# A four-layer graph network on one core: messages put straight into their second order, and the GpSimd adds of two node passes given up

## The chip, the core and the metric

The kernel runs on one core of a Trainium2 chip. The metric is device time in microseconds. A core has TensorE (PE), VectorE (DVE), ScalarE (ACT), GpSimd (POOL) and SyncE (SP); the last issues DMAs and computes nothing. All tensors named below are float32 if nothing else is said.

## The reference

A graph has 100,000 nodes with 64 features and 50,000 edges, sorted by destination. Four layers follow each other, each as `x = x + layer(relu(layernorm(x)))`:

```
y_self = x @ lin_self_W + lin_self_b
y_s2d = _pna(x, dst, src, ...)      # layer 1: messages received at dst
y_d2s = _pna(x, src, dst, ...)      #          and messages received at src
return y_self + (1.0 - a) * y_s2d + a * y_d2s
...
_pna:  m = einsum('etf,tfg->etg', h, preW) + preb          # one message for each edge
       agg = concatenate([mean, mn, mx, std])               # over the edges of a receiver
       out = concatenate([agg, agg * amp, agg / amp])       # amp = log(deg + 1) / AVG_LOG
       out = einsum('ntf,tfg->ntg', concatenate([xt, out]), postW) + postb
       return out @ linW + linb
```

Layer 2 (gcn) sums scaled neighbour rows, multiplies and adds a bias. Layer 3 makes softmax messages, layer 4 is two graph attention convolutions. Layers 3 and 4 are not touched by the change.

## The kernel before, in words

The program is one list of stages; a barrier of all engines ends each. Nodes are taken in 50 chunks of 2048 (128 partitions by `CJ` = 16 nodes), edges in `S.B` = 98 batches of 512 (`TB` = 4 groups of 128). What is known of a node only through its edges is scattered to a table in DRAM that holds one row for each node.

1. `norm_count_pass` (about 134 to 622 us): layer norm of x into the table h, and a histogram of the source nodes.
2. `s2d_sort_pass` (L1322, 622 to 2770 us): for each batch, GpSimd issues 16 indirect DMAs of 128 rows: 8 gathers of h (L1390), 4 times `place` (L1405) and 4 times `scatter` of the finished rows into agg_a (L1397). The messages of the first direction are made, scanned along the sorted receivers, and turned into rows. Beside it the products `p_b` give the other direction's messages, which ScalarE copies into `back` (L1557) and SP stores in edge order into `msgs` (L1442). A counting sort runs in the same pass: VectorE and TensorE find the place of each edge in the order by source, and `place` scatters a row of four integers (key, 0, slot, 0) to `rows_b` at that place. SP also issues one step of `zero_steps` in each of the first 50 batches, which fills agg_b and gcn_delta with zeros.
3. `prepare_order("order_b")` (L401, 2770 to 2803 us): loads rows_b three times (current, previous, next row), finds where a key begins and ends, counts each receiver's edges, and leaves flags in DRAM, indices and counts in SBUF.
4. `pna_pass` for d2s (L653, 2803 to 4011 us): for each batch GpSimd gathers the messages by slot (4 times L693); TensorE transposes them (L753); ScalarE makes the message, its square and the pair for the maximum and minimum (L780 to L788) and the penalty (L792); VectorE scans twice (L820, L822), multiplies (L826), takes the variance (L830, L831); ScalarE squares and takes the root (L798, L800); TensorE multiplies (8 products, L761 and L762); VectorE forms the rows from three parts (L842, L844, L846), and GpSimd scatters them to agg_b (L701).
5. `pna_out_pass` (first node pass, L1104 and L1187 on, 4011 to 4857 us): loads x, h, ga (agg_a) and gb (agg_b) for each chunk. GpSimd adds x + ga, + gb, + base_b into `rest` (L1152 to L1154) and later y + gcn_b into `yb` (L1161). VectorE adds the product to `rest` (y, L1219), runs the layer norm (L897 to L913), scales by the degree (hs, L1228) and adds z (L1236).
6. `sum_pass` for gcn (4857 to 5960 us): gathers, scan, product, scale on VectorE, scatter into gcn_delta.
7. `gcn_out_pass` (second node pass, 5960 to 6668 us): GpSimd makes x2 = xin + din (L2072) and xb = x2 + node_b (L2073); VectorE waits for both, runs the norm, and adds two products (L2125, L2126).

The order of work on each engine is the order in which its function writes it; engines meet through semaphores. `skewed` and `interleaved` run a second part of chunk c-1 behind the first of chunk c.

## Time and profile before

| | us |
|---|---|
| median of 3 runs (12377.45 to 12392.68) | 12390.21 |
| profiled execution, its own time | 12382.69 |
| span of the profiled execution | 12381.1 |
| PE busy | 7545.6 |
| DVE busy | 7636.7 |
| ACT busy | 3152.1 |
| POOL busy | 7637.9 |

The shares of the page are means over stages with different limits, so the stages are read one by one. A POOL instruction of the kind DMA_INDIRECT is the time in which GpSimd writes the descriptors of 128 rows; the transfer comes later. A float32 matmul shows as two instructions. The granted clock of TensorE over the whole span is 0.709 of full speed.

### The profile page before, as it was taken

The page shows a single profiled execution, that of the slowest core. Times are in us where ns is not written, and L with a number is a line of the kernel's source. Part 1 is how long each engine was busy: PE and PEld are TensorE (multiplying, and loading weights), DVE is VectorE, ACT ScalarE, POOL GpSimd, SP SyncE. Part 2 cuts the span into 40 slices and gives each one's busy share as a digit, 9 for nine tenths or more (in the row PEclk, how much of TensorE's full clock was granted, in tenths as well). Part 3 has the DMA queues.
Part 4 walks back from the last instruction along what each step waited for, and adds up shares of the span by engine and source line. Part 5 has one row for each costly group of instructions (what it writes and reads, how often), then busy time and mean ns, then how long its engine had stood idle before and what let it go on. Part 6 is the DMA issues. An engine that isn't in the chain of part 4 may idle for free. (4 is left out here: it accounts for less than half of the span.)

```text
span 12381.1 us, 132020 instructions
## 1 busy us (share of the span) xinstructions
PE 7545.6 (61%) x34206; PEld 5613.2 (45%) x34206; DVE 7636.7 (62%) x18396; ACT 3152.1 (25%) x5874; POOL 7637.9 (62%) x6674
## 2 busy tenths in 40 slices
PE   3566666654554454333455555557888888887776
PEld 2445555543444443222343222224666566665665
DVE  6978888876665996111454333334666677776665
ACT  0122222223333221000111000004556433332211
POOL 0077777766776666777435777772000477776777
PEclk8677777776666776555566666667888899997555
DMA  5344432222222453111232222222222222222222
GB/s 193 109 121 120 124 95 75 73 65 63 63 64 67 182 191 133 31 33 34 106 130 83 33 33 34 34 33 80 107 109 109 82 68 68 71 70 67 73 74 68
DMA packets 740706, 1042.34 MB, mean 84 GB/s; under 512 B 296012, under 2 KB 435323, under 8 KB 732884
## 3 DMA queue, kind: packets, MB, share of 16 engines
q1 hardware_dynamic: 431188, 598.10, 15.4%
q0 software_dynamic: 251408, 208.17, 8.4%
q10 hardware_dynamic: 57600, 230.22, 4.6%
q8 instruction: 204, 3.34, 0.1%
q14 instruction: 306, 2.51, 0.1%
HBM read 625.43 MB, written 436.10 MB: 86 GB/s over the span
## 5 line engine op out<-in xcount | busy, mean ns | idle before, releaser
L1495 PE MATMUL s2d_p_row<-s2d_at,s2d_hot_turned 128*128 128x208 f16 x3136 | 554.5, 367 | 773.8 <-DVE s2d_found L1659 773.0
L1390 POOL DMA_INDIRECT s2d_ends<-h,index_a x784 | 812.1, 1036 | 238.8 <-issue 237.2
L1866 POOL DMA_INDIRECT m_got<-ends,index_a x784 | 751.9, 959 | 238.8 <-issue 216.8
L1495 PEld LDWEIGHTS s2d_p_row<-s2d_at,s2d_hot_turned 128*128 128x128 f16 x3136 | 421.8, 140 | 881.1 <-issue 448.4
L2290 POOL TENSOR_TENSOR v_hx<-v_x,weights_bias 128x1024 f32<-128x1024 f32 x50 | 118.1, 2364 | 1132.1 <-DMA out_nodes<-v_ob 1122.9
L1855 POOL DMA_INDIRECT base<-m_rows,m_target x392 | 657.5, 1677 | 123.6 <-issue 118.9
L1976 DVE TENSOR_TENSOR m_m<-m_p_m,m_got 128x64 f32<-128x64 f32 x98 | 22.0, 225 | 1034.8 <-DMA m_got<-ends,index_a 1034.8
L1923 PE MATMUL m_p_o<-weights_sum_w,m_tot 16*128 16x64 f32 x784 | 187.0, 415 | 651.7 <-ACT m_tot L1950 651.7
L1915 PE MATMUL m_p_tot<-m_same,m_factors 128*16 128x512 f32 x784 | 561.0, 883 | 9.4 <-DVE m_factors L2008 8.3
L2231 DVE SCALAR_TENSOR_TENSOR v_g<-v_elu_low,v_elu_high 128x512 f32<-128x512 f32 x400 | 348.2, 890 | 345.0 <-ACT v_elu_high L2228 290.2
L693 POOL DMA_INDIRECT d2s_ends<-msgs,index_b x392 | 457.3, 1167 | 164.4 <-issue 116.7
L1305 POOL DMA_INDIRECT gcn_delta<-gcn_rows,index_a x392 | 468.9, 1196 | 123.2 <-issue 118.9
L701 POOL DMA_INDIRECT agg_b<-d2s_rows,index_b x392 | 393.8, 1005 | 230.5 <-DVE d2s_rows L846 165.6
L2309 PE MATMUL v_p_f<-v_t_t,weights_conv_pair 128*128 128x512 f32 x800 | 503.3, 751 | 38.7 <-ACT v_elu_high L2228 34.6
L1405 POOL DMA_INDIRECT rows_b<-keys_rows,s2d_rank x392 | 428.7, 1094 | 136.0 <-issue 115.8
L2518 POOL DMA_INDIRECT tx<-a_rows,index_a x392 | 424.3, 1082 | 138.7 <-issue 118.3
L1923 PEld LDWEIGHTS m_p_o<-weights_sum_w,m_tot 16*128 16x128 f32 x784 | 171.7, 319 | 744.6 <-issue 744.6
L2319 PE MATMUL v_p_o<-weights_conv,v_g 128*128 128x66 f32 x3200 | 427.4, 292 | 123.6 <-issue 102.8
L2319 PEld LDWEIGHTS v_p_o<-weights_conv,v_g 128*128 128x128 f32 x3200 | 411.6, 208 | 196.8 <-issue 192.9
L2530 POOL DMA_INDIRECT a_pair<-hx,a_src_half x392 | 383.6, 979 | 169.8 <-issue 118.8
L1760 DVE TENSOR_TENSOR_SCAN gcn_sums<-gcn_fl,gcn_last,gcn_vals 64x512 f32<-64x512 f32 x98 | 125.3, 1278 | 585.2 <-ACT gcn_vals L1748 585.2
L3037 POOL DMA_INDIRECT b_got<-tx,index_a x392 | 390.5, 996 | 143.0 <-issue 118.9
(512 smaller groups left out, 24440.8 us busy)
## 6 DMA issues: line engine op xcount, KB each, us to landing
hx<-v_hx ACTq DMA_DIRECT2D x50, 1152.0 KB
s2d_fl<-flags_a SPq DMA_DIRECT2D x98, 512.0 KB
d2s_fl<-flags_b SPq DMA_DIRECT2D x98, 512.0 KB
tx<-v_tx ACTq DMA_DIRECT2D x50, 528.0 KB
agg_a<-zeros POOLq DMA_DIRECT2D x25, 1040.0 KB, 41.9
agg_b<-zeros SPq DMA_DIRECT2D x25, 1040.0 KB, 5.4
o_ga<-agg_a SPq DMA_DIRECT2D x50, 520.0 KB
o_gb<-agg_b SPq DMA_DIRECT2D x50, 520.0 KB
```

What stands on the lines that cost most here:

```text
L693: pool.indirect_dma_start(ends[:, k, j, :], None, table, slots_of(index, f, g, k)).then_inc(gathered[k], 16)
L701: pool.indirect_dma_start(aggregates, slots_of(index, end_field, h, k), rows[:, k, :], None, bounds_check=S.NP - 1, oob_is_err=False).then ...
L1305: pool.indirect_dma_start(self.target[0], slots_of(self.index, self.target[1], h, k), self.rows[:, k, :], None, bounds_check=S.NP - 1, oob ...
L1390: pool.indirect_dma_start(ends[g % NG][:, k, j, :], None, table, slots_of(index, j, g, k)).then_inc(gathered[g % NG][k], 16)
L1405: pool.indirect_dma_start(rows_out[:, :], bass.IndirectOffsetOnAxis(rank[h % NR][:, k:k + 1], 0), keys.rows[:, h, k, :], None).then_inc(pl ...
L1495: ins = pe.matmul(p_row[:, i, 0:S.HI], hot_turned[u][:, j, k * P:(k + 1) * P], at[u][:, w, j, :], start=(w == 0 and j == 0), stop=(w == 1 ...
L1855: pool.indirect_dma_start(node_rows, bass.IndirectOffsetOnAxis(target[h % NG][:, k:k + 1], 0), rows[h % 2][:, k, :], None, compute_op=ALU. ...
L1866: pool.indirect_dma_start(got[g % NG][:, k, j, :], None, ends, slots_of(index, 1 - j, g, k)).then_inc(gathered[g % NG], 16)
L1915: ins = pe.matmul(p_tot[0:MSG, :], factors[u][:, k, :], same[u][:, k, :], start=(k == 0), stop=(k == TB - 1))
L2309: pe.matmul(p_f[f][:, :], W.conv1_pair[:, w % 2, f * P:(f + 1) * P], turn.out[:, w // 2, :, :].rearrange("p a b -> p (a b)"), start=True, ...
L2319: ins = pe.matmul(p_o[w % 2][:, i * NW2:(i + 1) * NW2], g[f][:, i * P:(i + 1) * P], W.conv2[:, f, :], start=(f == 0), stop=(f == HALVES - 1))
L2518: pool.indirect_dma_start(tx, slots_of(index, 2, h, k), rows[h % NR][:, k, 0:NW2], None, bounds_check=S.NP - 1, oob_is_err=False).then_inc ...
```

## The change

Five things are changed.

- The messages of the second direction get a 65th column with their key (the source node), and `place` scatters these rows (260 bytes) straight to their sorted place in `msgs`. The table rows_b, the integer rows `keys.rows`, SP's store of `back` and its wait on `b_taken` go away. There are six `back` buffers, each free again when its scatter has landed.
- `sorted_order` stands where `prepare_order("order_b")` stood. It loads the whole of `msgs` in four pieces, copies the key column out, and gets the neighbours' keys by shifting within SBUF and by two small DMAs.
- `d2s_pass` stands where `pna_pass` stood. SP loads each batch of messages in order with one DMA; GpSimd only scatters. Buffers are doubled. ScalarE scales two of the three parts of a row (8 instructions), VectorE adds them in three wide instructions.
- The tables agg_b and gcn_delta are filled with a bias row (base_b, gcn_b) where they were filled with zeros, and each scattered row carries the bias as well. In the gcn pass one VectorE instruction of 128x256 becomes four of 128x64.
- The GpSimd function of both node passes is gone. The adds of the biases are no longer needed in the first one; the others are done by VectorE.

```diff
@@ s2d_sort_pass @@
                 def place(h):
                     pool.wait_ge(rank_made, h + 1)
+                    pool.wait_ge(b_taken, h + 1)
                     pool.nop(nofuse=True)
                     for k in range(TB):
-                        pool.indirect_dma_start(rows_out[:, :], bass.IndirectOffsetOnAxis(rank[h % NR][:, k:k + 1], 0),
-                                                keys.rows[:, h, k, :], None).then_inc(placed[h % NR], 16)
+                        pool.indirect_dma_start(msgs, bass.IndirectOffsetOnAxis(rank[h % NR][:, k:k + 1], 0),
+                                                back[h % NB][:, k, :], None).then_inc(placed[h % NR], 16)
...
-                    sp.wait_ge(b_taken, g + 1)
-                    sp.dma_start(msgs[where, :].rearrange("(k p) f -> p k f", p=P), back[u][:, :, :]
-                                 ).then_inc(b_stored[u], 16)
...
+                    if g >= NB:
+                        act.wait_ge(placed[(g - NB) % NR], 16 * TB * ((g - NB) // NR + 1))
+                    act.copy(back[g % NB][:, :, D:DK], keys.src[:, g, :].unsqueeze(2))
+                    act.copy(back[g % NB][:, :, 0:D], p_b[:, :, :]).then_inc(b_taken, 1)
@@ sorted_order, new (DK = 65) @@
+        by_batch = rows.rearrange("(b s) f -> b s f", s=BS)
+                for k in range(TB):
+                    if k >= 2:
+                        sp.wait_ge(keys_taken, k - 1)
+                    sp.dma_start(piece[k % 2][:, :, :], by_batch[:, k * P:(k + 1) * P, :]).then_inc(loaded[k % 2], 16)
...
+                for k in range(TB):
+                    dve.wait_ge(loaded[k % 2], 16 * (k // 2 + 1))
+                    dve.tensor_copy(key[:, k * P:(k + 1) * P], piece[k % 2][:, :, D]).then_inc(keys_taken, 1)
@@ d2s_pass, new @@
+            @block.tensor
+                def messages(g):
+                    pe.wait_ge(loaded[g % NG], 16 * (g // NG + 1))
+                    if g >= 2:
+                        pe.wait_ge(x_made, g - 1)
+                    for k in range(TB):
+                        ins = pe.transpose(p_m[g % 2][0:D, k * P:(k + 1) * P], got[g % NG][:, k, 0:D], K.ident[:, :])
+                    ins.then_inc(turned, 1)
+                def products(g):
+                    pe.wait_ge(std_made, g + 1)
+                    if g >= 2:
+                        pe.wait_ge(rows_made, g - 1)
+                    ...                                   # the 8 products of before
+                    ins.then_inc(out_ready, 1)
+                messages(0)
+                for g in range(B):
+                    if g + 1 < B:
+                        messages(g + 1)
+                    products(g)
+            @block.scalar
+                def take(g):
+                    act.wait_ge(turned, g + 1)
+                    ...                                   # msg (2), pair (2), pen, as before
+                def scaled(g):
+                    act.wait_ge(out_ready, g + 1)
+                    for j, by in enumerate((counts.amp, counts.ramp)):
+                        for k in range(TB):
+                            ins = act.activation(part[u][:, j, k, :], outs(u, j + 1)[:, k, :], ACT.Copy,
+                                                 scale=by[:, g, k:k + 1])
+                    ins.then_inc(part_made, 1)
+                take(0)
+                for g in range(B + 1):
+                    if g + 1 < B:
+                        take(g + 1)
+                    if g:
+                        scaled(g - 1)
+                    if g < B:
+                        squares(g)
+                        roots(g)
+            @block.vector
+                def put(g):
+                    dve.wait_ge(part_made, g + 1)
+                    ...                                   # waits for scattered[r] from batch 4 on
+                    dve.tensor_copy(rows[r][:, :, D:DAW], counts.cnt[:, g, :].unsqueeze(2))
+                    link(dve.tensor_tensor(rows[r][:, :, 0:D], outs(u, 0), part[u][:, 0, :, :], ALU.add))
+                    link(dve.tensor_tensor(rows[r][:, :, 0:D], rows[r][:, :, 0:D], part[u][:, 1, :, :], ALU.add))
+                    dve.tensor_tensor(rows[r][:, :, 0:D], rows[r][:, :, 0:D],
+                                      side.minus0[:, :].unsqueeze(1).to_broadcast([P, TB, D]), ALU.add).then_inc(rows_made, 1)
+                    dve.wait_ge(rows_made, g + 1)
+                for g in range(B + 1):
+                    if g < B:
+                        scans(g)
+                    if g:
+                        put(g - 1)
+                    if g < B:
+                        variance(g)
@@ pna_out_pass @@
                 def first(c, u, m):
+                    ready(dve, loaded[u], m, 64)
+                    chain.link(dve.tensor_tensor(rest[:, :, :], xin[u][:, :, :], ga[u][:, :, 0:D], ALU.add))
+                    chain.link(dve.tensor_tensor(rest[:, :, :], rest[:, :, :], gb[u][:, :, 0:D], ALU.add))
                     ready(dve, y_ready, c)
-                    ready(dve, rest_made, c)
...
-                    dve.tensor_tensor(z[u][:, :, :], by_pairs(p_z[:, :, :]), yb[u][:, :, :], ALU.add).then_inc(z_made, 1)
+                    dve.tensor_tensor(z[u][:, :, :], by_pairs(p_z[:, :, :]), y[u][:, :, :], ALU.add).then_inc(z_made, 1)
@@ gcn_out_pass @@
                 def first(c, u, m):
+                    ready(dve, loaded[u], m, 32)
+                    dve.tensor_tensor(x2[u][:, :, :], xin[u][:, :, :], din[u][:, :, :], ALU.add).then_inc(x2_made, 1)
                     ready(dve, x2_made, c)
                     norm.center(dve, chain.link, c, x2[u][:, :, :])
+                    chain.link(dve.tensor_tensor(xb[u][:, :, :], x2[u][:, :, :], by_node(W.node_b[:, :], D), ALU.add))
@@ sum_pass (gcn) @@
-                        ins = dve.tensor_tensor(rows.rows[:, :, :], p_o[:, :, :], ...)
+                        for k in range(TB):
+                            ins = dve.scalar_tensor_tensor(rows.rows[:, k, :], p_o[:, k, :], ..., K.fill_g[:, 0, :], ALU.mult, ALU.add)
```

## Rows read from the trace of the kernel before

**Rows 1.** Busy time by stage: s2d, d2s, both node passes (busy us, instructions).

```profile
622.00:2770.00 2148.00, 1332.16 (x7648) 1109.67 (x7648) 1734.27 (x5102) 541.09 (x883) 1640.91 (x1572) 0.76 0.33 96
...
2803.00:4011.00 1208.00, 617.95 (x1960) 504.04 (x1960) 757.69 (x1960) 452.91 (x687) 851.11 (x784) 0.65 0.20 62
4011.00:4857.00 846.00, 414.18 (x2400) 378.00 (x2400) 761.16 (x550) 174.06 (x300) 523.00 (x200) 0.72 0.49 187
...
5960.00:6668.00 708.00, 348.58 (x1200) 310.85 (x1200) 372.96 (x550) 121.94 (x200) 235.61 (x100) 0.62 0.35 128
```

**Rows 2.** Groups of instructions, s2d scatters (busy, mean ns, idle before).

```profile
L1405 POOL DMA_INDIRECT rows_b<-keys_rows,s2d_rank x392 | 428.7, 1094 | 136.0 <-issue 115.8 <-DVE s2d_rank L1666 17.1 <-PE s2d_p_t L1459 3.0
...
L1397 POOL DMA_INDIRECT agg_a<-s2d_rows,index_a x392 | 398.9, 1018 | 119.5 <-issue 97.8 <-DVE s2d_rank L1666 21.6
```

**Rows 3.** Timeline of the stage between s2d and d2s (start us, length us).

```profile
2769.62 0.34 SPq L423 DMA_DIRECT2D order_b_cur<-rows_b  x1
...
2781.43 0.61 DVE L437 CAST order_b_key<-order_b_cur 98x512 f32<-98x512 int32 x1 [34.76 <-DMA order_b_nxt<-rows_b]
```

**Rows 4.** Busy time by stretch, the fullest DMA stretch found (last columns: clock, share, GB/s).

```profile
4012.00:4022.00 10.00, 2.57 (x11) 2.18 (x12) 0.00 (x0) 1.17 (x2) 3.14 (x2) 0.50 1.00 381
```

**Rows 5.** Timeline of the d2s pass, one batch.

```profile
3501.07 1.28 DVE L820 TENSOR_TENSOR_SCAN d2s_sums<-d2s_fl,d2s_last_sum,d2s_msg 128x512 f32<-128x512 f32 x1 [2.44 <-ACT d2s_pen L792]
...
3505.22 0.69 DVE L830 TENSOR_TENSOR d2s_agg<-d2s_agg,d2s_square 64x512 f32<-64x512 f32 x1 [0.69 <-ACT d2s_square L798]
...
3506.40 0.63 ACT L800 ACTIVATE d2s_agg<-d2s_agg 64x512 f32<-64x512 f32 x1 [1.21 <-DVE d2s_agg L831]
...
3509.56 0.68 ACT L780 ACTIVATE d2s_msg<-d2s_p_m,d2s_bias 64x512 f32<-64x512 f32 x1 [2.54 <-PE d2s_p_m L753]
...
3510.82 1.01 PE L761 MATMUL d2s_p_o<-d2s_mean_std,d2s_agg 128*128 128x192 f32 x2 [1.29 <-DVE d2s_rows L846]
...
3512.35 0.63 ACT L792 ACTIVATE d2s_pen<-d2s_fl 128x512 f32<-128x512 f32 x1
...
3513.18 1.28 DVE L820 TENSOR_TENSOR_SCAN d2s_sums<-d2s_fl,d2s_last_sum,d2s_msg 128x512 f32<-128x512 f32 x1 [2.41 <-ACT d2s_pen L792]
...
3515.46 0.56 PE L762 MATMUL d2s_p_o<-d2s_max_min,d2s_tops 128*128 128x192 f32 x2
```

**Rows 6.** Timeline of the d2s pass, a burst of TensorE that speeds up.

```profile
2819.64 1.01 PE L761 MATMUL d2s_p_o<-d2s_mean_std,d2s_agg 128*128 128x192 f32 x2 [3.79 <-ACT d2s_agg L800]
...
2823.83 0.60 PE L753 MATMUL d2s_p_m<-ident,d2s_ends 128*64 128x128 f32 x4
```

**Rows 7.** Groups by shape, ScalarE.

```profile
L780 ACT ACTIVATE d2s_msg<-d2s_p_m,d2s_bias 64x512 f32<-64x512 f32 x98 | 66.8, 682 | 253.5 <-PE d2s_p_m L753 253.4
...
L3136 ACT COPY b_carry<-b_p_a 128x65 f32<-128x65 f32 x294 | 60.3, 205 | 301.7 <-PE b_p_a L3108 301.7
L1099 ACT COPY e_t_t<-e_t_p 128x512 f32<-128x512 f32 x100 | 58.4, 586 | 154.8 <-PE e_t_p L1091 150.2 <-DVE e_ends L2126 4.6
```

**Rows 8.** Timeline of ScalarE, two neighbours without a wait.

```profile
9000.17 0.70 ACT L2228 ACTIVATE v_elu_high<-v_p_f,weights_bias 128x512 f32<-128x512 f32 x1
9000.74 0.71 ACT L2227 ACTIVATE v_elu_low<-v_p_f,weights_bias 128x512 f32<-128x512 f32 x1
```

**Rows 9.** One tile: a VectorE operation of 128x256 (min, median, max ns).

```profile
L1769 DVE TENSOR_TENSOR gcn_rows<-gcn_p_o,counts_a x98: 423/425/426, 4870.2 to 5941.9; 128x256 f32<-128x256 f32 x98
```

**Rows 10.** Groups of instructions, VectorE in the first node pass.

```profile
L1228 DVE TENSOR_TENSOR o_hs<-o_h,o_norm_inv 128x1024 f32<-128x1024 f32 x50 | 149.0, 2979 | 3.9
...
L913 DVE SCALAR_TENSOR_TENSOR o_h<-o_norm_off,o_norm_inv 128x1024 f32<-128x1024 f32 x50 | 134.4, 2688 | 1.7
...
L903 DVE TENSOR_SCALAR o_norm_var<-o_ga 128x16 f32<-128x16 f32 x50 | 89.7, 1794 | 0.0
...
L906 DVE TENSOR_SCALAR o_norm_var<-o_norm_var 128x16 f32<-128x16 f32 x50 | 49.8, 996 | 1.7
```

**Rows 11.** Timeline of the second node pass, first VectorE instruction of a step.

```profile
6312.31 1.22 DVE L897 TENSOR_REDUCE e_norm_sum<-e_x 128x16 f32<-128x1024 f32 x1 [4.94 <-POOL e_xb L2073]
```

More of the change, by code:

```diff
@@ L652, in pna_pass, with d2s_pass @@
+def d2s_pass(nc, S, K, side, table, index, flags, counts, aggregates):
+    n = "d2s"
+    B, NG, NR = S.B, 4, 4
     with Stage(nc) as c:
@@ L654, in sb, with two @@
             return c.enter_context(nc.sbuf_tensor(f"{n}_{x}", shape, dt))
+        def two(x, shape, dt=F32):
+            return [sb(f"{x}{u}", shape, dt) for u in range(2)]
         def ps(x, shape):
@@ new lines, in d2s_pass @@
+        fl, pen = two("fl", [P, 2, BS]), two("pen", [P, BS])
+        msg, pair = two("msg", [P, BS]), two("pair", [P, BS])
+        sums, tops, agg = sb("sums", [P, BS]), two("tops", [P, BS]), two("agg", [P, BS])
+        square = sb("square", [P, BS])
+        last_sum, last_top = sb("last_sum", [P, 1]), sb("last_top", [P, 1])
+        part = two("part", [P, 2, TB, D])
+        rows = [sb(f"rows{r}", [P, TB, DAW]) for r in range(NR)]
+        p_m = [ps(f"p_m{u}", [P, BS]) for u in range(2)]
+        p_o = [ps(f"p_o{u}", [P, 2, 2, 256]) for u in range(2)]
@@ L715, in _ @@
+                for r in range(NR):
+                    pool.wait_ge(scattered[r], 16 * TB * len(range(r, B, NR)))
             @block.sync
             def _(sp):
-                def body(g, u, m):
-                    if not (isinstance(g, int) and g < 2):
-                        sp.wait_ge(mean_made, g - 1)
-                    sp.dma_start(fl[u][:, :, :], flags[0:2, bass.ds(g * BS, BS)].partition_broadcast(P)
-                                 ).then_inc(flags_in[u], 16)
-                    if other:
-                        ready(sp, b_taken, g)
-                        sp.dma_start(other[1][bass.ds(g * BS, BS), :].rearrange("(k p) f -> p k f", p=P),
-                                     back[:, :, :]).then_inc(b_stored, 16)
@@ L809, in _ @@
[L809 to L820 removed]
+                link = Chain(dve, own).link
@@ L1350, in s2d_sort_pass @@
         last_sum, last_top, sign = sb("last_sum", [P, 1]), sb("last_top", [P, 1]), sb("sign", [P, 1])
-        back, part = two("back", [P, TB, D]), sb("part", [P, D])
+        back, part = [sb(f"back{r}", [P, TB, DK]) for r in range(NB)], sb("part", [P, D])
         rows = [sb(f"rows{r}", [P, TB, DAW]) for r in range(NR)]
@@ L2062, in _ @@
                 skewed(sp, pairs, first, nothing)
-            @block.gpsimd
-            def _(pool):
-                chain = Chain(pool, pool_own)
-                def first(c, u, m):
-                    ready(pool, loaded[u], m, 32)
-                    if not (isinstance(c, int) and c < 2):
-                        pool.wait_ge(z_made, c - 1)
-                    chain.link(pool.tensor_tensor(x2[u][:, :, :], xin[u][:, :, :], din[u][:, :, :], ALU.add))
-                    pool.tensor_tensor(xb[u][:, :, :], x2[u][:, :, :], by_node(W.node_b[:, :], D), ALU.add
-                                       ).then_inc(x2_made, 1)
-                skewed(pool, pairs, first, nothing, chain)
             @block.tensor
@@ L3272, in _, with filling @@
                         rows_out(s - 2)
-def zero_fill(S, K, table, width, filled):
+def filling(S, table, width, rows, filled):
     step = 2 * CJ * width // TB
@@ L3287, in zero_fill, with filling_steps @@
     return run
-def zero_steps(S, K, table, width):
+def filling_steps(S, table, width, rows):
     step = 2 * CJ * width // TB
```

399 lines of the change are left out of this document (183 added, 216 removed).

## The prediction

> **What bounds the kernel now.** I first cut the span into stages by busy time [rows 1], because the shares of the whole page fit no stage. Four stages of the five that change carry the cost. In s2d GpSimd is busy 1641 of 2148 us, in 1572 instructions; between two of them lies about 0.3 us (136.0 us before 392 of them) in which next to nothing is waited for [rows 2], which makes 21.6 of the 21.9 us of a batch: it is the bound, at 16 indirect DMAs a batch. In d2s no engine is full (VectorE 758, GpSimd 851 of 1208 us), so there it is a chain through several engines that counts, and I read one batch in the timeline [rows 5]: from scan to scan 12.11 us, over the pass 12.1. In the first node pass VectorE is busy 761 of 846 us. In the second it is busy 373 of 708 us and stands still 4.9 us in a step while GpSimd makes its two sums [rows 11]. The stage between s2d and d2s waits 11.8 us for its loads before VectorE begins [rows 3].
>
> **The s2d pass.** GpSimd still issues 16 indirect DMAs a batch. `place` costs 1094 ns in the mean with 16-byte rows, `scatter` with rows of 260 bytes 1018 ns [rows 2]. So wide rows are not dearer to issue; if `place` came down to the scatter's price it would give 392 x 0.076 = 30 us, if its excess is a matter of what else runs at that moment it gives nothing. New waits: `place` waits for `b_taken`, four batches old, with 8 gathers of the present batch ahead of it on the queue: free. ScalarE's copy waits for a scatter six batches back, issued two batches earlier: free. Its extra copy of 128x4 (about 0.2 us) lies on an engine that is busy 541 of 2148 us. SP loses a store and a wait; its fills were hidden and stay so. I take 0, with ends of -30 and +20.
>
> **The stage between.** Now 50,176 rows x 260 bytes = 13.05 MB are loaded where three times 16 bytes a row, 2.4 MB, were. At the 381 GB/s of the fullest stretch [rows 4] that is 34 us; at the rate of the old loads (2.4 MB in 11.8 us, their latency included, 204 GB/s) [rows 3] it is 64 us. I take 45 us, since four large transfers bear the latency once: +33. Two conversions, a transpose and a copy fewer give back about 2 us. Sum +31, ends +20 and +50.
> The Trainium skill ("DMA: Bandwidth & Descriptors", "Why a DMA increments its semaphore by 16 and not by 1") says that a transfer uses the largest number of DMA engines up to 16 that divides its outermost dimension; for 98 rows that is 14. By it the floor would be an estimated 39 us where full width gives 34; no row here shows the number of engines.
>
> **The d2s pass.** This is the part that decides. GpSimd drops from 8 to 4 DMAs a batch, some 5.3 us, and is out of it. But the written orders close a ring. After the root of batch g-1, TensorE runs the products of g-1 and only behind them the transposes of g+1. ScalarE stands at `take(g+1)`, ahead of `scaled(g-1)` in its order, and needs those transposes. VectorE stands at `put(g-1)`, which needs `scaled`, and has `variance(g)` behind it. The root of g needs that. Nothing in this ring overlaps; the scans (3.5 us, ready since the round before), GpSimd, and SP's loads (four buffers) lie beside it. Its steps:
> - products and four transposes: in [rows 5] the products begin at 3510.82 and end at 3516.02, 5.20 us; in [rows 6] products and transposes together take 4.79 us (2819.64 to 2824.43). The first product (two instructions, one row) lasts 1.01 us, the last 0.56: within the burst the clock goes from its lower level, 1.2 GHz, to 2.4, earlier or later; the stage is granted 0.65 [rows 1]. All at the lower level would be 5.3 + 1.2 (the four transposes of 0.60 doubled) = 6.5. I take 5.75, between 4.8 and 6.5.
> - `take`, four activations and the penalty: 3509.56 to 3512.98, 3.42 [rows 5].
> - `scaled`, eight activations of 128x64 from PSUM: a copy of 65 columns takes 205 ns; a column operand (here the scale) added 96 ns where 512 columns went from 586 to 682 [rows 7]; and neighbours without a wait start 0.57 us apart although each lasts 0.70 [rows 8]. 8 x (0.205 + 0.096 - 0.12) + 0.12 = 1.6; I take 1.7, ends 1.5 and 2.45 (no overlap).
> - `put`: a small copy, 0.08, and three adds of 128x256 at 0.425 [rows 9] with 0.04 between: 1.42.
> - `variance`: 3505.22 to 3506.40, 1.18 to the start of the root; the root 0.63 [rows 5].
> - four more handovers of about 0.04: 0.16.
> Sum 5.75 + 3.42 + 1.7 + 1.42 + 1.18 + 0.63 + 0.16 = 14.26 us against 12.08: 98 x 2.18 = +214 us, start and end of the pass as before. Ends: 13.2 (+110) with the fast burst, 15.8 (+365) with the slow burst and no overlap on ScalarE.
>
> **First node pass.** VectorE gets two adds, 2 x 1.26 (an uncontended 128x1024 add takes 1.22, as the second pass shows for its reduction [rows 11], and 0.04 between): +2.52 a step. GpSimd leaves, and with it the times when VectorE's instructions are stretched: `hs` 2.98, `h` 2.69 us in the mean where their size takes 1.23, `var` 1.79 and 1.00 where 16 columns take 0.17 [rows 10]. That is 1.75 + 1.46 + 0.83, and about 0.7 for L903, of which most hides the wait for ScalarE's square: 4.7 a step. 846 / 50 = 16.9; 16.9 - 4.7 + 2.5 = 14.7, and the wait for `rest` at the start is over. -115 us. Ends: -150, and -50 if the product for y becomes the last to come, since it has only about 1 us in hand. The transfers (187 GB/s over 16.9 us now [rows 1], 3.2 MB a step) would run at 220 GB/s against 381 seen [rows 4].
>
> **Second node pass.** The 4.94 us stand goes [rows 11]; x2 adds 1.26; xb fills the wait for the square and adds 0.2; 0.3 for the turn of the loop. 14.16 - 4.94 + 1.76 = 11.0: -155 us, ends -175 and -110. Next in line is TensorE's product for z.
>
> **Rest.** gcn: four small instructions of VectorE for one wide one, 0.7 us more, hidden by the four gathers that GpSimd issues meanwhile (4 x 1.3 us, the price of the scatters in [rows 2]): 0. If that cover were gone: +70. Setup +2, norm pass -4: -2.
>
> **Sum.** +214 + 31 - 115 - 155 - 2 = -27 us: 12382.7 to 12356 for the profiled execution. The median of the runs is 7 us above it, so 12360.
>
> **Rivals.**
> 1. Slower: TensorE stays at the lower level through the burst, because it stands still 8.5 us before each. Ring 15.0, d2s +286, sum +45: 12435; with ScalarE's eight not overlapping 15.7, +114: 12505. It decides from a ring of 14.54 us on, where d2s eats the 239 us that the rest gives. For: in [rows 5] the clock rose only with the last product. Against: the burst of [rows 6] was 1.7 us shorter than one at the lower level.
> 2. The ring does not close, because some engine runs ahead in a way that I misread. Then ScalarE's 6.4 us and VectorE's 6.3 us bound a period of about 9: d2s -300, sum about -540: 11850. For: the buffers are doubled as if for this. Against: the three written orders.
> 3. By the Trainium skill ("ScalarE: Activation LUTs", "What ACT_TABLE_LOAD costs") neighbouring activations start (186 + 0.833N) ns apart with one column operand, 239 ns for 64 columns. As a mechanism of this kernel: `scaled` is 2.0 instead of 1.7, the ring 14.56, the sum +2: 12392, no change. Its rule also has the overlap that rows 8 show.
> 4. The node passes give only their poor ends (-50 and -110), because a product or a load is last: sum +83: 12473.
>
> **How the numbers follow.** A change of under 0.2% (25 us) cannot be told from none here. The forecast, 12360 with its own range 12290 to 12430, has 0.55 (0.36 faster, 0.14 same, 0.05 slower); rival 1 has 0.19 (0.03 same, 0.16 slower); rival 2 0.08 (faster); rival 3 0.10 (0.02 faster, 0.06 same, 0.02 slower); rival 4 0.08 (0.02 same, 0.06 slower). Faster 0.46, same 0.25, slower 0.29. The range 12265 to 12480 leaves out rival 2 and the far end of rival 1.
>
> **What would show it.** d2s: scans 14.3 us apart, VectorE idle before `put` for ScalarE's `scaled`, ScalarE idle before `take` for TensorE; a period near 9 means the ring was misread. First node pass: `h` and `hs` at 1.23 us, steps of 14.2. Second: steps of 10.9, no idle time before the first reduction. Between: 45 us to the last piece. s2d: 2148 us as before. The prediction is wrong if the ring is off by 1 us, which is 98 us, more than all other doubts together.

## The result: 1.0% faster, more than predicted

| | us |
|---|---|
| changed kernel, median of 4 runs (12254.36 to 12268.55) | 12258.64 |
| kernel before on the same chip, median of 4 (12377.45 to 12392.68) | 12388.13 |
| ratio, with its 95% interval | 0.9898 [0.9881, 0.9915] |
| span of the profiled execution, before and after | 12381.1, 12257.6 |

Predicted were 12360 and a range of 12265 to 12480: the direction was right, the time lies below the range. Cut where each stage begins, the two profiled spans differ like this (us):

| stage | before | after | difference | predicted |
|---|---|---|---|---|
| setup, norm, s2d (to the first load of the stage between) | 2769.6 | 2766.3 | -3.3 | -2 |
| between (order_b, to the first load of flags in d2s) | 33.0 | 75.3 | +42.3 | +31 |
| d2s | 1207.5 | 1358.3 | +150.8 | +214 |
| first node pass | 849.3 | 716.1 | -133.2 | -115 |
| gcn | 1097.6 | 1099.0 | +1.4 | 0 |
| second node pass | 715.8 | 550.5 | -165.3 | -155 |
| message, sums, both attention passes (untouched) | 5708.3 | 5692.1 | -16.2 | 0 |
| sum | 12381.1 | 12257.6 | -123.5 | -27 |

The table by stage of the changed kernel, which answers to [rows 1] (window; length; busy us and instructions of TensorE, its weight loads, VectorE, ScalarE, GpSimd; granted clock; DMA share; GB/s):

```profile
624.00:2766.00 2142.00, 1328.28 (x7647) 1106.06 (x7646) 1731.97 (x5097) 549.84 (x980) 1635.86 (x1569) 0.76 0.32 96
2766.00:2841.00 75.00, 2.72 (x12) 1.71 (x12) 15.46 (x25) 1.81 (x2) 0.00 (x0) 0.50 0.64 179
2841.00:4200.00 1359.00, 509.28 (x1960) 476.82 (x1960) 572.56 (x1080) 613.06 (x1471) 410.56 (x392) 0.63 0.21 55
4200.00:4916.00 716.00, 408.25 (x2400) 373.89 (x2400) 590.08 (x651) 173.36 (x300) 0.00 (x0) 0.76 0.59 221
6015.00:6565.00 550.00, 333.24 (x1200) 296.60 (x1200) 490.07 (x650) 121.08 (x200) 0.27 (x1) 0.66 0.46 167
```

In d2s (third line) GpSimd has half as much to do as before and VectorE and TensorE have less; ScalarE, which took over two parts of each row, has more (613 us for 453). The pass is longer all the same, and no engine is busy even half of it. One batch in the timeline, against [rows 5] (start us, length us, engine, line; in brackets the idle time and what ended it):

```profile
3511.31 0.63 ACT L870 ACTIVATE d2s_agg<-d2s_agg 64x512 f32<-64x512 f32 x1 [2.06 <-DVE d2s_agg L918]
3511.99 1.01 PE L838 MATMUL d2s_p_o<-d2s_mean_std,d2s_agg 128*128 128x192 f32 x2 [8.48 <-ACT d2s_agg L870]
...
3515.36 0.72 PE L839 MATMUL d2s_p_o<-d2s_max_min,d2s_tops 128*128 128x192 f32 x2
3515.91 0.49 PE L838 MATMUL d2s_p_o<-d2s_mean_std,d2s_agg 128*128 128x192 f32 x2
...
3516.57 0.60 PE L828 MATMUL d2s_p_m<-ident,d2s_got 128*64 128x128 f32 x4
3517.20 0.68 ACT L855 ACTIVATE d2s_msg<-d2s_p_m,d2s_bias 64x512 f32<-64x512 f32 x1 [5.26 <-PE d2s_p_m L828]
...
3520.53 1.73 ACT L879 ACTIVATE d2s_part<-d2s_p_o,counts_b 128x64 f32<-128x64 f32 x8
...
3522.34 0.17 DVE L925 COPY d2s_rows<-counts_b 128x4 f32<-128x4 f32 x1 [7.57 <-issue]
...
3523.79 0.69 DVE L917 TENSOR_TENSOR d2s_agg<-d2s_agg,d2s_square 64x512 f32<-64x512 f32 x1
...
3524.97 0.63 ACT L870 ACTIVATE d2s_agg<-d2s_agg 64x512 f32<-64x512 f32 x1 [2.07 <-DVE d2s_agg L918]
```

Read it from root to root. Each step starts within 0.08 us of the end of the one before (`scaled` even 0.09 us before the penalty ends): root with its handover 0.68, products and transposes 5.18, take 3.36, scaled 1.81, put 1.45, variance 1.18, in all 13.66 us. TensorE stands for the root (8.48), ScalarE for the transposes (5.26), VectorE ahead of `put` (7.57, with no releaser named; by its written order it waits for `scaled`, which ends 0.08 us before it starts). The mean over 97 batches is 13.59.

In the first node pass, where [rows 10] had stretched instructions, the groups of VectorE (busy, mean ns of one, idle before) now have every wide one at its size's time:

```profile
L1288 DVE TENSOR_TENSOR o_hs<-o_h,o_norm_inv 128x1024 f32<-128x1024 f32 x50 | 61.3, 1225 | 3.9
L1000 DVE SCALAR_TENSOR_TENSOR o_h<-o_norm_off,o_norm_inv 128x1024 f32<-128x1024 f32 x50 | 61.2, 1225 | 1.7
```

The stage between stands still for its four pieces, 56.4 us from the first load (2766.28) to the last copy; its timeline:

```profile
2781.77 0.27 DVE L706 COPY order_b_key<-order_b_piece 98x128 f32<-98x128 f32 x1 [15.33 <-DMA order_b_piece<-msgs]
2795.50 0.27 DVE L706 COPY order_b_key<-order_b_piece 98x128 f32<-98x128 f32 x1 [13.46 <-DMA order_b_piece<-msgs]
2809.55 0.27 DVE L706 COPY order_b_key<-order_b_piece 98x128 f32<-98x128 f32 x1 [13.78 <-DMA order_b_piece<-msgs]
2822.64 0.27 DVE L706 COPY order_b_key<-order_b_piece 98x128 f32<-98x128 f32 x1 [12.82 <-DMA order_b_piece<-msgs]
```

### The profile page after: what moved, and what is told of

Its sections match the earlier page's. It is cut to its first block and busy times, and to the rows that moved or that the text cites. A ratio compares the mean times of both kernels' runs of the same rounds, so it can differ in the third digit from the quotient of the medians.

```text
span 12257.6 us, 127893 instructions
## 1 busy us (share of the span) xinstructions
PE 7417.4 (61%) x34202; PEld 5570.5 (45%) x34202; DVE 7443.2 (61%) x18010; ACT 3322.3 (27%) x6756; POOL 6408.6 (52%) x5980
## 3 DMA queue, kind: packets, MB, share of 16 engines
q1 hardware_dynamic: 431296, 608.94, 16.2%
## 5 line engine op out<-in xcount | busy, mean ns | idle before, releaser
L1357 POOL DMA_INDIRECT gcn_got<-scaled,index_a x392 | 375.9, 959 | 844.0 <-POOLq L65 724.9
L838 PE MATMUL d2s_p_o<-d2s_mean_std,d2s_agg 128*128 128x192 f32 x784 | 313.3, 497 | 826.2 <-ACT d2s_agg L870 826.2
L838 PEld LDWEIGHTS d2s_p_o<-d2s_mean_std,d2s_agg 128*128 128x128 f32 x784 | 220.2, 303 | 852.7 <-ACT d2s_agg L870 852.7
L1463 POOL DMA_INDIRECT msgs<-s2d_back,s2d_rank x392 | 425.3, 1085 | 137.4 <-issue 113.7
L2559 POOL DMA_INDIRECT tx<-a_rows,index_a x392 | 417.2, 1064 | 141.9 <-issue 117.9
L1782 PE MATMUL gcn_p_t<-ident,gcn_got 128*64 128x128 f32 x392 | 153.7, 393 | 531.5 <-DMA gcn_got<-scaled,index_a 398.2
```

The costliest lines, as they stand in the source:

```text
L838: pe.matmul(o, agg[u][:, k * P:(k + 1) * P], side.mean_std[:, :], start=True, stop=False)
L1463: pool.indirect_dma_start(msgs, bass.IndirectOffsetOnAxis(rank[h % NR][:, k:k + 1], 0), back[h % NB][:, k, :], None).then_inc(placed[h % N ...
L2559: pool.indirect_dma_start(tx, slots_of(index, 2, h, k), rows[h % NR][:, k, 0:NW2], None, bounds_check=S.NP - 1, oob_is_err=False).then_inc ...
```

## The experiments

The chips that ran them gave 12360 to 12373 for the kernel before, so totals are compared as ratios to it; the changed kernel at its 0.9898 would be about 12240 there. "A batch" is the distance of the first and the last scan of d2s, over 97.

### Is the ring real? Three ways of opening it

First, TensorE alone: the transposes run two batches ahead.

```diff
                 messages(0)
+                messages(1)
                 for g in range(B):
-                    if g + 1 < B:
-                        messages(g + 1)
+                    if g + 2 < B:
+                        messages(g + 2)
                     products(g)
```

> The changed kernel, with one edit in d2s: TensorE transposes two batches ahead, so that no transposes stand between the products of g-1 and the take of g+1. Ring theory: what is left of the ring is root 0.63, products 4.7, scaled 1.65, put 1.45, variance 1.2, handovers 0.15 = 9.8 us a batch where the changed kernel has 13.59; d2s shorter by 98 x 3.8 = 370 us, the whole at 11885. ScalarE's take (3.4) then lies beside the products. Rival (the pass is bound by something outside the ring: SP's loads, the buffers, contention): less than 100 us gained. Rival 2 (TensorE's clock): with less idle time before the burst the products come down to 4.0 and the period to 9.1.

Measured: 10.20 us a batch, 11910.8, ratio 0.9633 [0.9616, 0.9649]. The ring theory holds to 0.4 us; nearly all of that is the burst (the run of TensorE's work behind a root), whose products take 5.05 here (3508.40 to 3513.45), not 4.7:

```profile
3508.40 1.01 PE L838 MATMUL d2s_p_o<-d2s_mean_std,d2s_agg 128*128 128x192 f32 x2 [4.75 <-ACT d2s_agg L871]
...
3512.96 0.49 PE L839 MATMUL d2s_p_o<-d2s_max_min,d2s_tops 128*128 128x192 f32 x2
```

The idle time before the burst fell from 8.48 to 4.75 us and the burst got no shorter: the second rival falls.

Second, the orders of the other two engines:

```diff
 # ScalarE
                         take(g + 1)
-                    if g:
-                        scaled(g - 1)
                     if g < B:
                         squares(g)
                         roots(g)
+                    if g:
+                        scaled(g - 1)
 # VectorE
                         scans(g)
-                    if g:
-                        put(g - 1)
-                    if g < B:
                         variance(g)
+                    if g:
+                        put(g - 1)
```

> The changed kernel, with two written orders changed in d2s and TensorE's left: ScalarE does take(g+1), squares(g), roots(g), scaled(g-1), and VectorE does scans(g), variance(g), put(g-1). Ring theory: scaled and put leave the ring, and what is left is root 0.63, products and transposes 5.2, take 3.4 (its last wait excepted), square 0.69, variance 1.2, handovers 0.15 = 11.2 us a batch; d2s shorter by 98 x 2.4 = 235 us, the whole at 12025. If the ring was not what bound the pass, the gain is none.

Measured: 11.50 us a batch, 12016.5, ratio 0.9716 [0.9699, 0.9732]. Again the ring, 0.3 us longer than expected, and again the burst makes up most of it: in the batch from 3503.86 it stays at the lower level to its end, and products and transposes take 6.35 us (3504.53 to 3510.88). Over 95 batches of the trace they take 5.44 in the mean, where 5.2 were put in.

Third, both edits together:

> Both edits in d2s together (TensorE two batches ahead; ScalarE: take, squares, roots, scaled; VectorE: scans, variance, put). A sum of busy times says that the fullest engine bounds it: ScalarE 6.4 us of work, 7.7 with its wait for the variance. A ring drawn from the orders says otherwise: put(g-1) 1.45, scans(g) 3.55, square 0.69, variance 1.2, root 0.63, scaled(g-1) 1.65 close a ring of 9.2 us between VectorE and ScalarE with TensorE outside. By the ring the pass takes 98 x 9.2 = 902 + 30 us, the whole at 11830; by the busy times 11680.

Measured: 9.24 us a batch, 11816.9, ratio 0.9556 [0.954, 0.9572]. The expected ring was 9.2. No engine is full here, and the sum of busy times would have promised 7.7: a second ring, between VectorE and ScalarE, lay under the first.

### The term that was mis-sized: the burst

```diff
...
                     if g + 2 < B:
                         messages(g + 2)
+                        for k in range(14):
+                            ins = pe.transpose(p_w[0:D, 0:P], got[(g + 2) % NG][:, k % TB, 0:D], K.ident[:, :])
+                        ins.then_inc(warmed, 1)          # frees got
                     products(g)
```

> The changed kernel with TensorE two batches ahead, as in the first experiment (10.20 us a batch), and 14 transposes more in each batch, whose result nobody reads, in the 4.3 us in which TensorE stood still before the products. Clock theory: the products take 5.05 us because three quarters of them run at the lower level of the clock after the idle time; kept busy, TensorE runs them at the higher one, 8 x 0.49 = 3.9 us; the ring is 9.1 a batch and the whole 105 us less than without, 11805. Rival (the transposes are too long for the gap, or the clock doesn't follow): the products start late or take 5.05 still; 10.2 or more a batch, 11911 or more.

Measured: 9.35 us a batch, 11827.8, ratio 0.9566 [0.9549, 0.9582], 83 us less than without. The stage is granted 0.86 of the clock, not 0.66, and TensorE stands only 3.22 us before the burst shown:

```profile
3503.96 0.59 PE L840 MATMUL d2s_p_o<-d2s_mean_std,d2s_agg 128*128 128x192 f32 x2 [3.22 <-ACT d2s_agg L878]
3504.39 0.49 PE L841 MATMUL d2s_p_o<-d2s_max_min,d2s_tops 128*128 128x192 f32 x2
3504.72 0.80 PE L840 MATMUL d2s_p_o<-d2s_mean_std,d2s_agg 128*128 128x192 f32 x2
...
3507.87 0.64 PE L841 MATMUL d2s_p_o<-d2s_max_min,d2s_tops 128*128 128x192 f32 x2
```

Now this burst begins at the higher level, drops to the lower and rises again: 4.55 us, between the forecast 3.9 and the 5.05 without. Over the whole pass the products take 4.11 us in the mean and 5.06 without the extra transposes, which is about what the batch lost. Work that nobody needs made the kernel 0.7% faster. The same in the changed kernel's own ring, with 44 transposes between `messages(g + 1)` and `products(g)`:

> The changed kernel with its orders as they are and 44 transposes more in each batch, read by nobody, between TensorE's real transposes and the wait for the next root. It measures the mis-sized term by itself. If the burst is what the clock makes of it, products and transposes take 8 x 0.49 + 0.3 = 4.3 us where the changed kernel has 5.2: 12.7 us a batch, 85 to 90 us less in all, 12155. If the extra transposes run at the lower level themselves (44 x 0.3 = 13 us), they outlast the gap, and the ring is longer than 13.6. If the burst is bound by something else, 13.6 as before.

Measured: 13.23 us a batch, 12205.0, ratio 0.9865 [0.9849, 0.9882]: 0.37 us a batch and 35 us in all, where 85 to 90 were forecast. In the mean products and transposes take 4.80 us for 5.18, which is the whole gain. TensorE had again been idle for 3.69 us, ran half the burst at the higher level and then fell:

```profile
3507.81 0.59 PE L840 MATMUL d2s_p_o<-d2s_mean_std,d2s_agg 128*128 128x192 f32 x2 [3.69 <-ACT d2s_agg L876]
...
3509.22 0.82 PE L840 MATMUL d2s_p_o<-d2s_mean_std,d2s_agg 128*128 128x192 f32 x2
...
3511.75 1.05 PE L830 MATMUL d2s_p_m<-ident,d2s_got 128*64 128x128 f32 x4
```

So the burst took 5.18 (changed kernel), 4.99 (this one) or 6.35 us (the one with the two orders changed) with the same instructions, only by where in it the clock changed.

### No ring at all

```diff
 # TensorE: messages(g + 3) ahead of products(g)
 # ScalarE, in one round
+                        squares(g)
+                        take_msg(g + 2)
+                        penalty(g + 2)
+                        roots(g)
+                        scaled(g - 1)
+                        take_pair(g + 2)
 # VectorE, in one round
                         scans(g)
-                        put(g - 1)
+                        put(g - 2)
                         variance(g)
 # flags: four buffers for two
```

> The changed kernel with d2s ordered so that no ring of engines is longer than one engine's own work: TensorE transposes three batches ahead; ScalarE does squares(g), msg(g+2), pen(g+2), roots(g), scaled(g-1), pair(g+2); VectorE does scans(g), put(g-2), variance(g); four buffers for the flags. ScalarE has 0.65 + 1.38 + 0.63 + 0.63 + 1.7 + 1.4 = 6.4 us of work, VectorE 3.55 + 1.45 + 1.18 = 6.2, TensorE 5.1 + 0.6 to 6.3, GpSimd 5.2. Forecast: 6.6 us a batch, d2s 98 x 6.6 + 35 = 680 us, the whole 2.65 x 98 = 260 us below the kernel with both edits, 11560. Rival: TensorE, at the lower clock for its whole burst, is the bound at 6.9; then 11590. Rival 2: the transfers (640 KB a batch, 97 GB/s) or GpSimd's scatters beside VectorE's work stretch it to 7.5; 11650.

Measured: 6.24 us a batch where 6.6 were forecast, d2s 641.9 us, 11522.4, ratio 0.9318 [0.9302, 0.9333]. Now engines are full (busy time of PE, weight loads, VectorE, ScalarE, GpSimd):

```profile
2845.00:3450.00 605.00, 398.58 (x1922) 351.82 (x1920) 564.60 (x1059) 590.72 (x1440) 404.94 (x377) 0.86 0.47 121
...
3201.79 1.75 ACT L886 ACTIVATE d2s_part<-d2s_p_o,counts_b 128x64 f32<-128x64 f32 x8
...
3207.45 1.28 DVE L920 TENSOR_TENSOR_SCAN d2s_sums<-d2s_fl,d2s_last_sum,d2s_msg 128x512 f32<-128x512 f32 x1 [0.91 <-ACT d2s_pen L868]
...
3208.01 1.75 ACT L886 ACTIVATE d2s_part<-d2s_p_o,counts_b 128x64 f32<-128x64 f32 x8
```

ScalarE is busy 98% of these 605 us, VectorE 93%. ScalarE's own round takes 6.22 us (3201.79 to 3208.01) and bounds the pass; VectorE's takes 6.11 where it doesn't wait (3213.56 to 3219.67), and now and then it stands for ScalarE's penalty, as at 3207.45. Neither transfers nor GpSimd stretch it. Before most bursts TensorE stands 2.6 us or less; of 13 bursts in a row, 9 run at the higher level from end to end (products of 0.49 us), the others wholly or partly at the lower. The first line here begins one that stays at the lower level, the second the one after it:

```profile
3201.82 1.00 PE L838 MATMUL d2s_p_o<-d2s_mean_std,d2s_agg 128*128 128x192 f32 x2 [2.53 <-ACT d2s_agg L877]
...
3208.04 0.59 PE L838 MATMUL d2s_p_o<-d2s_mean_std,d2s_agg 128*128 128x192 f32 x2
```

### Node passes

> The kernel before, with one part of the change: in the second node pass GpSimd is gone and VectorE makes x2 and xb. My theory of that pass: a step loses the 4.94 us in which VectorE stood for GpSimd's two adds, and more, since the step measured 10.65 us after the change: the pass 550 us where it takes 716 before, the whole at 165 us (1.3%) less than the kernel before on the same chip. Rival (the gain came with the other parts, such as a better place in DRAM of the tables read): less than 120 us. A second question read from the same run: the four stages that no part of the change touches were 16 us shorter after it. If that comes with the removed table or with what runs before them, they are as before here (message pass 1777, second attention pass 1039); if it is the spread from one execution to the next, they can be anywhere within 10 us.

Measured: 12202.8, ratio 0.9865 [0.9848, 0.9881]; the pass 549.4 us where the kernel before takes 715.8. So this part is worth 166 us, alone and without the rest. The second question is taken up below, with the kernel before run again.

The next kernel gives the adds `x + ga` and `+ gb` back to GpSimd, and loads each piece of the stage between as 96 and 2 rows:

```diff
 # first node pass
+            @block.gpsimd
+                    chain.link(pool.tensor_tensor(rest, xin[u], ga[u][:, :, 0:D], ALU.add))
+                    pool.tensor_tensor(rest, rest, gb[u][:, :, 0:D], ALU.add).then_inc(rest_made, 1)
...
 # VectorE
-                    chain.link(dve.tensor_tensor(rest, xin[u], ga[u][:, :, 0:D], ALU.add))
-                    chain.link(dve.tensor_tensor(rest, rest, gb[u][:, :, 0:D], ALU.add))
```

> The changed kernel with two edits in two stages, each read from its own stage. (a) First node pass: the two adds into rest (x + ga, + gb) are GpSimd's again, as in the kernel before (which had two more adds on GpSimd). Contention theory: VectorE loses 2 x 1.26 us of work a step and gets back half of the 4.7 us by which four GpSimd adds stretched it: 13.7 a step, the stage within 20 us of the 716 of the changed kernel, and single VectorE instructions of 128x1024 at 2 us or more. Rival (the stretches have another cause, such as the transfers): no stretched instruction, 11.4 a step, 590 us. (b) Stage between: each piece is loaded as rows 0 to 95 and rows 96 and 97 in two transfers. If 98 rows took 14 of the 16 DMA engines, the four pieces (56.4 us) take 49 to 50; if the rate is that of whatever the rows go through, 56 as before.

Measured: 12222.7, ratio 0.9884 [0.9867, 0.99]. (a) The pass takes 694.4 us, 13.4 a step (13.7 by the contention theory, 11.4 by its rival), 22 us less than the changed kernel. `h` is stretched again:

```profile
L1001 DVE SCALAR_TENSOR_TENSOR o_h<-o_norm_off,o_norm_inv 128x1024 f32<-128x1024 f32 x50 | 127.6, 2552 | 1.7
L994 DVE TENSOR_SCALAR o_norm_var<-o_norm_var 128x16 f32<-128x16 f32 x50 | 37.7, 754 | 1.7
L1298 DVE TENSOR_TENSOR o_hs<-o_h,o_norm_inv 128x1024 f32<-128x1024 f32 x50 | 61.3, 1225 | 3.9
```

The stretching costs 1.33 us (`h`) and 0.58 us (L994) a step, where the two adds cost VectorE 2.52. So of the 133 us of this pass none came from moving these two adds, which costs 22: what gained was that the two bias adds are gone from GpSimd. The timeline shows how the stretch comes about:

```profile
4502.65 2.16 POOL L1235 TENSOR_TENSOR o_rest<-o_rest,o_gb 128x1024 f32<-128x1024 f32 x1
4503.28 2.60 DVE L1001 SCALAR_TENSOR_TENSOR o_h<-o_norm_off,o_norm_inv 128x1024 f32<-128x1024 f32 x1
```

`h` starts inside GpSimd's add, which ends at 4504.81, and ends 1.07 us after that, close to its own 1.23. The Trainium skill ("SBUF — State Buffer", "SBUF: two separate sides") says that the one of VectorE (with two inputs from SBUF) and GpSimd that starts first holds a shared port pair for its whole instruction and the other stands still; this trace agrees to 0.16 us. (b) The last piece was there after 68 us, where 49 to 50 or 56 were forecast: they came 20, 18, 18 and 12 us apart, and not 14. The loads are slower, see below.

The reverse in the second pass, xb on GpSimd, with the pieces loaded in four transfers of 32 edges each:

> The changed kernel with two edits in two stages. (a) Second node pass: xb goes back to GpSimd (x2 stays on VectorE). VectorE loses 1.26 us a step, which stood partly in the wait for ScalarE's square (1.1 us); GpSimd's add of 2.17 us falls on the reduction or on h and stretches it by 1.3 to the end of its own run. Contention theory: 10.3 to 11.0 a step, the pass within 20 us of 550. Rival (only the wait counts, and GpSimd costs nothing where VectorE doesn't wait for it): 9.4 to 9.6 a step, 490. (b) Stage between: each piece is loaded in four transfers of 32 edges a batch (8,320 bytes in a row's run instead of 33,280). Long-run theory: runs of 33 KB go at 18 GB/s an engine where the 4 KB runs of the node pass went at 24; with 8 KB the pieces come at over 300 GB/s, the last at 43 us instead of 56. Rival (the rate is set by the 98 rows, or by where they lie): 56 us.

Measured: 12278.8, ratio 0.9925 [0.9908, 0.9942]. (a) 599.7 us where 550.5 were, 11.6 a step: both theories missed. The stretch is there (L988, 0.17 us of work, takes 1.16 and ends with GpSimd's add), but the 1.26 us that VectorE gave up stood in its wait for ScalarE's square, so that it got almost nothing back:

```profile
6204.31 2.34 POOL L2123 TENSOR_TENSOR e_xb<-e_x,weights_node_b 128x1024 f32<-128x1024 f32 x1 [9.06 <-DVE e_x L2166]
6205.52 1.16 DVE L988 TENSOR_SCALAR e_norm_sum<-e_norm_sum 128x16 f32<-128x16 f32 x1
...
6209.06 1.22 DVE L995 TENSOR_REDUCE e_norm_var<-e_norm_sq 128x16 f32<-128x1024 f32 x1 [1.12 <-ACT e_norm_sq L1011]
```

(b) The last piece was there after 53.9 us instead of 56.4: the length of the runs is not what limits them.

### The loads of the stage between

> The changed kernel with two edits in two stages. (a) gcn: the four VectorE instructions of 128x64 that scale a row and add the bias are one of 128x256 again, which leaves the bias gcn_b out. If the four were hidden behind GpSimd's gathers, the stage takes what it takes with them (1084 to 1087 us on this chip); if they lie on the chain of a batch, it takes 5 to 10 us less. (b) Stage between: ahead of the loads by 98 rows, the same 13.05 MB are loaded once more into buffers that nobody reads, laid out over all 128 partitions (four transfers of 25,480 bytes a partition). If the rate of the pieces is set by the number of rows, these go at 350 to 380 GB/s, 35 to 38 us for the four; if it is that of long runs or of this table, at 240, 54 us. The stage grows by that time, and the message, sums and attention stages, which no edit touches, take what they take in the changed kernel.

Measured: 12260.7, ratio 0.9922 [0.9907, 0.9937]. (b) The same bytes over 128 partitions take 32.6 us (2766.90 to 2799.49) and the four pieces by 98 rows after them 58.2. The stretches of this kernel, of its loads by 128:

```profile
2768.00:2780.00 12.00, 0.00 (x0) 0.00 (x0) 0.00 (x0) 0.00 (x0) 0.00 (x0) 0.50 0.96 403
2780.00:2792.00 12.00, 0.00 (x0) 0.00 (x0) 0.00 (x0) 0.00 (x0) 0.00 (x0) 0.50 0.99 427
```

and of the changed kernel, by 98:

```profile
2780.00:2794.00 14.00, 0.00 (x0) 0.00 (x0) 0.27 (x1) 0.00 (x0) 0.00 (x0) 0.50 0.90 252
```

(a) gcn takes 1085.8 us with the one wide instruction (and without the bias gcn_b in its sums) and, with the four, 1080 to 1089 in the other kernels of this section and 1099 in the first profile of the changed one: no cost of the four stands out of the spread.

> The changed kernel with nine loads more ahead of those of the stage between, into the same buffers, read by nobody; each trio is two transfers together and then one alone. A: 98 rows, one every 101,920 bytes of the table, 33,280 bytes each. B: 96 such rows. C: 96 rows, one every 133,120 bytes, as the stage's own loads have them. Theory 1 (the number of rows): with 98 rows 14 DMA engines work, at 18 GB/s each whatever the distance, so A goes at 250 GB/s and the first two of it take 26 us. Theory 2 (the distance of the rows in DRAM): A at 350 GB/s or more, 18 us, B at 400, 16 us, and C at the 207 to 209 seen with 96 rows, 31 us.

Measured once: 12376.5, beside 12364.8 for the kernel before. A window in trio A, one in B, one in C:

```profile
2768.00:2782.00 14.00, 0.00 (x0) 0.00 (x0) 0.00 (x0) 0.00 (x0) 0.00 (x0) 0.50 0.89 259
...
2816.00:2824.00 8.00, 0.00 (x0) 0.00 (x0) 0.00 (x0) 0.00 (x0) 0.00 (x0) 0.50 0.97 208
...
2872.00:2884.00 12.00, 0.00 (x0) 0.00 (x0) 0.00 (x0) 0.00 (x0) 0.00 (x0) 0.50 0.90 191
```

The distance of the rows changes nothing for 98 of them, so theory 2 falls; theory 1 said nothing of 96 rows, and they are slower. The busy shares of such short windows scatter (0.97 and 0.90 for 96 rows), but the single packets of the traces settle how many engines work: with 98 rows 14 packets are in flight at nearly every moment, with 96 and with 128 rows 16. That agrees with the rule of the Trainium skill that the prediction cites (14 engines for 98 rows, 16 for 96). But more engines gave less (208 GB/s), because each was slower: a packet of 33,280 bytes took 1.78 us in trio A and 2.47 in B and C, one of 25,480 bytes to 128 partitions 0.95. Divided by the counts, an engine moved 18 GB/s to 98 partitions, 13 to 96 and 27 to 128; why, stays open.

### Untouched stages

> The kernel before, unchanged, with a profile on the chip of these experiments. It settles how much of the difference in the stages that the change doesn't touch is the chip or the execution. If the 16 us belong to the change, the message stage takes 1775 to 1779 here and the first attention pass 1594 to 1598, against 1764 to 1768 and 1578 to 1586 in the kernels built on the changed one; if they are the spread, the two sets overlap. The gcn stage: 1097.6 in the first profile of the kernel before, 1077.0 with the second node pass alone changed, 1083 to 1087 in the kernels built on the changed one: if the four instructions cost something, this run has 1075 to 1079.

Measured: 12369.1, ratio 1.0003. Message 1768.8, first attention pass 1602.2, gcn 1082.5. The message stage (1777 in the first profile of the kernel before, 1763 to 1770 in all others) was spread. The first attention pass was not: 1596, 1602 and 1608 in the three profiles of kernels built on the one before, 1576 to 1590 in those built on the changed one. Its scatters into tx take 1082 to 1087 ns in the mean there, 1041 to 1064 here. The second attention pass shows the same on a smaller scale: 1038 to 1039 us there, 1033 to 1035 here. The gcn stage took 1082.5, not the 1075 to 1079 that a cost of the four instructions would have meant.

```diff
-        mid_a, rows_a = (dram(x, [S.EP + 2, 4], I32) for x in ("mid_a", "rows_a"))
+        mid_a, rows_a, rows_b = (dram(x, [S.EP + 2, 4], I32) for x in ("mid_a", "rows_a", "rows_b"))
```

> The changed kernel with the table rows_b allocated again where the kernel before has it (0.8 MB ahead of all later tables; one small store of 128 rows goes into it, nothing reads it). It asks where the 15 to 20 us come from by which the first attention pass, which the change doesn't touch, is shorter in every kernel built on the changed one (1576 to 1590 us against 1596 to 1608), most of it in the scatters into tx: 1042 to 1064 ns against 1082 to 1087. Placement theory: the place of the later tables in DRAM sets it; with the table back the scatters take 1080 ns or more and the pass 1595 or more. Rival (something else): 1042 to 1064 ns and 1576 to 1590. Elsewhere 2 to 4 us more for the small store and its barrier.

Measured: 12241.9, ratio 0.9896 [0.9879, 0.9912]; 1052 ns, 1587 us. The place of the tables is not shown to be the cause; some 20 us (0.2%) of the two attention passes stay unexplained.

### A version that beats both

> The reordered d2s pass (6.24 us a batch) with two more edits. (a) The adds x + ga, + gb of the first node pass on GpSimd, which took that stage from 716 to 694 us: -20. (b) The four pieces of the sorted messages come by two queues in turn (the odd ones by ScalarE's). If the 240 GB/s is what one queue gives, the last piece is there at 40 us and not 56: -15; if it is what 98 rows give, nothing. The whole: 11522 - 20 = 11500, or 11487 with the two queues.

Measured: 11495.6, ratio 0.9304 [0.9291, 0.9316]. (a) The first node pass takes 692.2 us, as forecast. (b) The last piece came after 56.8 us: nothing from a second queue. This is 7.0% less than the kernel before and, by the two ratios, 6.0% less than the changed one.

## Why the prediction missed

- **The ring of d2s**: right as a mechanism, with the waits that were named, and shown by three kernels that opened it. Its size was off: 13.59 us, not 14.26. The step that failed is "I take 5.75, between 4.8 and 6.5": products and transposes took 5.18. The other terms were 3.42 (measured 3.36), 1.7 (1.81), 1.42 (1.45), 1.18 (1.18), and 0.79 for root and handovers (0.68). The 0.67 us between the sum and the mean are 63 us of the kernel, two thirds of the 97 by which the sum missed. The prediction gives no working for 5.75. Its rows had 5.20 for the products alone [rows 5], with the clock rising only at the last one, and 4.79 for products and transposes [rows 6]. In the changed kernel the last two of the eight products and the transposes run at the higher level, which gives a value between these two kinds of burst.
- **Rival 1** (the whole burst at the lower level) fell for the pass as a whole, though single batches do it (6.35 us above, in the kernel with the two orders changed; in the changed kernel one of 97). **Rival 2** (no ring) fell; its period of about 9 came only once the orders were changed. **Rival 3** fell: `scaled` took 1.81 from start to the handover, its eight instructions 1.73, where its rule said 2.0. **Rival 4** fell.
- **First node pass**: -133, not -115. A step went from 16.5 to 13.9 us. The moved adds were charged rightly (2.5 us); by difference the stretching was worth 5.1 us a step, where 4.7 were summed from four instructions.
- **Second node pass**: -165, not -155. A step went from 13.91 to 10.65, against 14.16 and 11.0; xb does fill the wait for the square, as said.
- **Stage between**: +42, not +31. The step that failed is "I take 45 us, since four large transfers bear the latency once". Both rates at hand were wrong for this shape: the 381 GB/s of [rows 4] belongs to 128 partitions, and 98 give 250. The nearest row was the old load by 98 rows (204 GB/s, 64 us), and the true 56 lies nearer to it than to the 34.
- **s2d, gcn, setup**: -3 and +1, as costed. `place` took 1085 ns in the mean with its wide rows, 1094 before: its excess over `scatter` (1026) was not a matter of the rows.
- **Untouched stages**: -16, which no term had. 8 of it, in the message stage, was spread; the rest, in the two attention passes, is open.
- The range began 95 us under the forecast, while the low ends of the terms together (+110, +20, -150, -175, -30, -2) come to -227, 200 us under it. Four of the five large terms came in below their value, none below its low end; half of that way, down to 12260, would still have missed the time by 1 us, and all of it would have held it.

## What to carry to other kernels

Draw the ring from the written orders before summing busy times: three reordered versions of this pass came out at 11.5, 10.2 and 9.2 us, within 0.4 us of such drawings, while no engine was full, and moving a few calls by one batch (with two more buffers for the flags) was worth some six times what the change itself gained. Before an add is moved off GpSimd, see whether it stands in a wait of VectorE (then it is free there) or not (then it can cost more than the stretching it ends). And price a load by the partitions it fills, from a row of the same shape.

## What the hardware showed

- A load of 33 KB rows into 98 partitions ran at about 250 GB/s, into 96 at about 200 (208 and 191 in the windows shown), one of 25 KB rows into 128 at 403 to 427. For 98 it made little difference by how many queues, in what runs (8 or 33 KB) or from what distance they came.
- The length of idle time alone did not decide the level at which a burst of TensorE starts: lower after 8.48, 4.75 and once after 2.53 us, higher after 3.22 and 3.69 us that followed upon extra transposes. In the kernel with both edits and no extra transposes, 22 of 96 bursts began at the higher level; the one at 3133.68 did so after 4.29 us, the one at 3142.95, after the same 4.29 us, didn't.
- The eight ScalarE activations of 128x64 with a column scale from PSUM start 0.2 us apart and take 1.73 us together, though each lasts 0.33 us in the mean.
